# One mask addition over two PSUM banks, and a tile's last sums moved from VectorE to GpSimd and ScalarE

## The chip, the cores and the metric

The kernel runs on the 8 cores of one Trainium2 chip. Every core works on 8 of 64 samples by itself, and nothing is exchanged between cores. The metric is the device time of the slowest core in microseconds.

## What is computed

`x` has 64 samples of 64 rows and 256 channels. Four conditioned layers follow each other. The change lies in the last one, a graph attention with 16 heads of 16 channels over the first 20 rows of each sample (ng = 20), in two directions d:

```python
self_feat = vcq @ W_self.T + b_self
output = self_feat
for d in range(2):
    aff = einsum('bnhd,bmhd->bnhm', qh, kh) / sqrt(16)
    aff = where(cond_adj[:, :, None, :] > 0, aff, NEG) + label_bias[:, :, None, :]
    w = softmax(aff, axis=-1)
    output = output + per_head(w @ kv, Wout[d]) + bout[d]
return exp_v + relu(output)
```

The layers ahead of it are a channel selection (a top half by a score), an attention with conditioned norms, called L1 here, and a linear attention, called L2. The graph attention is L3.

## The kernel before, in words

**Tiling.** A core holds its 512 rows as two groups, g0 and g1, of 256 rows, and each group as two tiles t of 128 rows. Both groups go through the same steps and are interleaved. All five engines run in program order and wait for each other on semaphores. TensorE (PE) multiplies, VectorE (DVE) and ScalarE (ACT) empty PSUM, GpSimd (POOL) reads and writes SBUF only.

**Order of the work.** On each engine a group's steps are a Python generator, and a string in `ORDER` (lines 44 to 49) says whose next step is issued: "0" and "1" for the groups, "p" and "q" for their selections, "a" for side work, "i" for clearing, "j" for the adjacency. An engine that waits in one step does nothing of the next, even if that is ready. A letter whose generator has ended does nothing.

**PSUM.** Each group has four banks A, B, C, D, laid out as two pairs of neighbours, (A, B) and (C, D).

**The L3 stage.** Per group there are four turns u, with tile t = u // 2 and direction d = u % 2. Turn u goes through:

- affinities u on PE (`affinities`, L845), 16 small products into two banks, B and D;
- mask step u on DVE: the mask is added bank by bank (L1212, two instructions of 128x160 into `z3`), then the maximum over 20 is taken, negated (L1216);
- subtraction u on POOL (L375), exponential u on ACT (L526), transposes u on PE (`turn3`, L858, into bank A), copy u on ACT (L529), weighing u on PE (`weigh3`, L872, into bank C);
- division u on DVE (`divide`): the reciprocal of the sums (L1188) and the product (L1191).

Division of d = 0 goes to `att`, of d = 1 to `att1`. After subtraction 1 and 3, POOL adds the layer's own features to `att` ("addition", L381). After divisions 1 and 3 DVE adds `att` to `att1` (L1197), takes the maximum with zero and adds the residual in one instruction (L1199, into `fin`), which SyncE writes out (L281) as l3_fin counts up. Keys are projected into bank B (L541, called by line 814) and values into bank C (`values`, L829); DVE spreads the keys (L1179) and ACT moves the values (L519).

**The order at the end of L3,** spelled out from the strings (a number is u). Before:

```
PE    g1 aff0, values, aff1 | g0 aff3, weigh1, transp2 | g1 transp0 | g0 weigh2 | g1 aff2, weigh0, transp1, aff3, weigh1 | g0 transp3 | g1 transp2, weigh2 | g0 weigh3 | g1 transp3, weigh3
DVE   g1 keys0 | g0 mask2 | g1 keys1, mask0, mask1 | g0 div1, L1197+L1199, mask3, div2 | g1 div0, mask2, div1, L1197+L1199, mask3, div2 | g0 div3, L1197+L1199 | g1 div3, L1197+L1199
POOL  g0 sub2 | g1 sub0, sub1 | g0 sub3, addition1 | g1 addition0, sub2, sub3, addition1
```

**Earlier steps that matter.** In L1, DVE multiplies the labels of the adjacency by a weight vector (`adjacency`, L989), which waits for the DMA of `adj`, and later reduces the products (L995). ACT copies a row of `side_rows` (L413, step "qrow"); SyncE then stores it and loads it back spread over the rows (L272, L275). In L2, PE turns the normalized rows (L577) and projects keys (L541, "2k"), queries (L556, "2q") and values (L556, "2v") of a group; the products after them are `ctx` (L777), y (L787) and the output product (L549).

Of the kernel before, what the change touches and what calls it, by code (L numbers as in the profile page):

```python
# [10 lines left out]
H, D = 16, 16  # L11
# [33 lines left out]
    "act": "ippa0i1a0i0a10101001101a01a0a010a1110i1000100101001101001a100010010101110111010111",  # L45
    "pool": "i00i1ia1a010ai001110001001i0110101010010110a011a11",
    "pe": "pqppqqappqqpqpqa0a01000a111100a010101101001001a101a101011000010100a0010111010010100100010011010011a1111000a10111110110a11",
    "dve": "ppqppqqpqpqa0a0101a10j0a00011011101001011011ja0011000101j1001000100000101010110111100j110101010a11100001111110011",
# [40 lines left out]
def build(nc, a, out):  # L89
    ctx = ExitStack()  # L90
    with ctx:
# [127 lines left out]
        l3_aff l3_z l3_max l3_sub l3_p l3_pt l3_pts l3_av l3_rec l3_o l3_add l3_r l3_fin l3_out ld_x""".split()  # L219
# [66 lines left out]
        def _(pool):  # L286
# [29 lines left out]
            def group(g):  # L316
# [54 lines left out]
                for u in range(4):  # L371
# [4 lines left out]
                    if u % 2 == 1:  # L376
# [4 lines left out]
                        pool.tensor_tensor(att[g][:, t], att[g][:, t], sfb[g][:, t], ALU.add).then_inc(s["l3_add", g], 1)  # L381

# [3 lines left out]
        def _(act):  # L386
# [39 lines left out]
            def group(g):  # L426
# [90 lines left out]
                for h in range(HQ):  # L517
                    at = slice(KEY * h, KEY * h + NG)
                    i = act.activation(vbd3[g][at, :, :, :, h, 0:D].rearrange("p b d q e -> p (b d) q e"),  # L519
                                       C_[at].rearrange("p (x q e) -> p x q e", q=HQ, e=D), ACT.Copy)  # L520
                i.then_inc(s["l3_vbd", g], 1)
                for u in range(4):
# [6 lines left out]
                    act.activation(p3t[g][:, u % 2], A_.rearrange("p (j r) -> p j r", r=P), ACT.Copy).then_inc(s["l3_pts", g], 1)  # L529

# [3 lines left out]
        def _(pe):  # L534
# [132 lines left out]
            def group(g):  # L667
# [145 lines left out]
                for d in range(2):  # L813
                    i = project_t(B_[:, d * KC * GB * NG:(d + 1) * KC * GB * NG], f"L3k{d}", lambda k: sft_b[:, k, :, 0:NG], GB * NG)
# [6 lines left out]
                def values():  # L821
                    o = WEIGHTS.index("L3o0")
                    for b in range(GB):
                        for d in range(2):
                            for k in range(KC):
                                for h in range(HQ):
                                    heads = w[:, o + d, k, :].rearrange("p (q h e) -> p q h e", h=HQ, e=D)[:, :, h, :]
                                    at = (b * 2 + d) * HQ * D
                                    i = pe.matmul(C_[KEY * h:KEY * h + NG, at:at + HQ * D], sft_b[:, k, b, 0:NG], heads,  # L829
# [3 lines left out]
                def affinities(u):  # L833
# [27 lines left out]
                def weigh3(u):  # L861
# [6 lines left out]
                    for j in range(4):  # L868
                        q = (j % 2) * 2 + j // 2
                        for b in range(2):  # L870
                            at = q * HQ * (D + 1)
                            i = pe.matmul(C_[64 * b:64 * b + 64, at:at + HQ * (D + 1)], p3t[g][:, u % 2, j, 64 * b:64 * b + 64],  # L872
# [20 lines left out]
        def _(dve):  # L893
# [134 lines left out]
            def group(g):  # L1028
# [145 lines left out]
                for d in range(2):  # L1174
                    if d == 1:
                        yield
                    for k in range(KC):
                        at = (d * KC + k) * GB * NG
                        i = dve.scalar_tensor_tensor(kbd3[g][:, d, k].rearrange("p h b j -> p h (b j)"), bc(B_[:, at:at + GB * NG], 1, HR),  # L1179
# [109 lines left out]
```

## Time and profile before

| | us |
|---|---|
| median of 4 runs | 137.91 (137.47 to 138.62) |
| the profiled execution's own time | 137.59 |
| its span, slowest core (core 5) | 135.8 |
| spans of the 8 cores | 132.6 to 135.8 |
| busy: PE, DVE, ACT, POOL | 107.6, 101.0, 58.9, 45.8 |

The span runs from the first to the last instruction of one core. The 1.8 us that the profiled time has beyond it lie around the span. A row of the timeline gives its start, its length, engine, line, operation, tiles and, in brackets, how long the engine was idle before it and whom it waited for.

### The profile page before, as it was taken

The numbers are of one execution on the slowest core, as the hardware profiler recorded it, in microseconds if no ns is written. First come the engines' busy times: TensorE is split into PE (matmuls) and PEld (weight loads), VectorE is DVE, ScalarE is ACT, GpSimd is POOL, SyncE is SP. The second block draws the span as 40 slices with busy tenths as digits, with TensorE's granted clock in tenths as the row PEclk, the third lists the DMA queues.
The fourth block names the chain that finished last, engine by engine and source line by source line (L and its number), as shares of the span: only waits on it lengthen the run. The fifth ranks groups of instructions, "written<-read, shape, count | busy, mean of one in ns | idle before, by whom it ended". The sixth has DMA issues, their size and how long they took to land.

```text
span 135.8 us, 3196 instructions; the slowest of 8 cores (132.6 to 135.8 us)
## 1 busy us (share of the span) xinstructions
PE 107.6 (79%) x1268; PEld 85.4 (63%) x1268; DVE 101.0 (74%) x253; ACT 58.9 (43%) x118; POOL 45.8 (34%) x62
## 2 busy tenths in 40 slices
PE   0579995699969999625999777999997999777740
PEld 0578682587836787404887556868885697666520
DVE  0129799996999998858988779886978337558863
ACT  3920003397345894801125508031577425583430
POOL 6000006854000002534448723595025452227230
PEclk9999959999999999995599999999999999999996
DMA  3899999999089400000000000000000000001011
GB/s 82 176 306 273 252 281 278 182 350 396 21 176 212 81 0 2 5 0 0 0 0 0 0 2 0 7 0 0 0 5 0 5 0 0 5 5 39 7 53 63
DMA packets 4879, 11.08 MB, mean 82 GB/s; under 512 B 504, under 2 KB 3448, under 8 KB 4480
## 3 DMA queue, kind: packets, MB, share of 16 engines
q1 hardware_dynamic: 4304, 10.50, 29.0%
q10 hardware_dynamic: 560, 0.38, 1.4%
q8 instruction: 10, 0.16, 0.5%
q14 instruction: 5, 0.04, 0.1%
HBM read 10.33 MB, written 0.55 MB: 80 GB/s over the span
## 4 chain that ended last, share of the span: by engine, by line
PE 37%; DMA 17%; DVE 16%; issue 15%; ACT 8%; POOL 4%; SPq 0%; ACTq 0%; POOLq 0%; DVEq 0%
PE bank L541 14%; DMA sample_rows<-kept 8%; DMA x<-in_x 5%; DMA kept<-side_rows 4%; PE bank L549 4%; DVE probt L925 3%; PE bank L556 3%; PE bank L829 3%; PE bank L577 2%; ACT ht L422 2%; ACT vbd L519 2%; POOL rstd L321 2%; PE bank L845 2%; PE bank L569 2%; POOL x L334 2%
## 5 line engine op out<-in xcount | busy, mean ns | idle before, releaser
L541 PE MATMUL bank<-ht,w 128*128 128x256 f32 x48 | 13.4, 431 | 2.3 <-ACT ht L422 1.4
L321 POOL TENSOR_TENSOR rstd<-mv,neg_half 128x2 f32<-128x2 f32 x8 | 5.8, 731 | 26.2 <-DVE mv L1010 22.4
L541 PEld LDWEIGHTS bank<-ht,w 128*128 128x128 f32 x48 | 9.8, 213 | 4.8 <-ACT ht L422 1.8
L375 POOL TENSOR_TENSOR z<-z,max 128x320 f32<-128x320 f32 x8 | 5.8, 726 | 17.8 <-DVE max L1216 17.6
L334 POOL TENSOR_TENSOR x<-h,sample_rows 128x256 f32<-128x256 f32 x4 | 2.9, 726 | 24.3 <-DVE h L1077 24.3
L541 PE MATMUL bank<-orow,w 128*128 128x80 f32 (+1 forms) x64 | 11.1, 329 | 0.0
L541 PEld LDWEIGHTS bank<-orow,w 128*128 128x128 f32 x64 | 9.4, 191 | 0.8 <-ACT orow L504 0.2
L577 PE MATMUL bank<-ident,z 128*128 128x128 f32 x24 | 4.4, 309 | 5.6 <-DVE z L1016 5.6
L598 PE MATMUL bank<-small,x 128*128 128x2 f32 x16 | 3.7, 352 | 5.8 <-DMA x<-in_x 5.8
L556 PE MATMUL bank<-w,ht 128*128 128x256 f32 x32 | 8.1, 404 | 0.0
L577 PEld LDWEIGHTS bank<-ident,z 128*128 128x128 f32 x24 | 3.0, 152 | 7.2 <-DVE z L1016 6.6
L556 PEld LDWEIGHTS bank<-w,ht 128*128 128x128 f32 x32 | 6.5, 209 | 1.2 <-issue 0.2
L598 PEld LDWEIGHTS bank<-small,x 128*128 128x128 f32 x16 | 3.6, 328 | 5.8 <-DMA small<-in_small 4.6
L872 PE MATMUL bank<-vbd,probt 128*64 128x68 f32 x128 | 5.3, 228 | 1.6 <-ACT probt L529 1.6
L512 ACT ACTIVATE prob<-bank,q0b 128x256 f32<-128x256 f32 x8 | 3.3, 468 | 7.0 <-PE bank L541 7.0
L858 PE MATMUL bank<-ident,z 128*128 128x128 f32 x32 | 5.0, 285 | 1.6 <-ACT z L526 1.5
L529 ACT ACTIVATE probt<-bank 128x512 f32<-128x512 f32 x8 | 4.7, 598 | 3.8 <-PE bank L858 3.8
L405 ACT ACTIVATE vbd<-neg_half 128x1088 f32<-128x1088 f32 (+1 forms) x4 | 6.3, 1563 | 0.0
L1016 DVE TENSOR_SCALAR z<-x,mv,rstd 128x256 f32<-128x256 f32 x12 | 4.4, 411 | 2.4 <-POOL rstd L321 2.4
L1212 DVE TENSOR_TENSOR z<-bank,tmask 128x160 f32<-128x160 f32 x16 | 4.4, 317 | 2.3 <-PE bank L845 2.3
L872 PEld LDWEIGHTS bank<-vbd,probt 128*64 128x64 f32 x128 | 4.3, 136 | 2.8 <-ACT probt L529 2.3
L519 ACT ACTIVATE vbd<-bank 20x512 f32<-20x512 f32 x8 | 4.8, 606 | 2.4 <-PE bank L829 2.3
(168 smaller groups left out, 286.3 us busy)
## 6 DMA issues: line engine op xcount, KB each, us to landing
w<-in_w SPq DMA_DIRECT2D x2, 1024.0 KB, 15.8
w<-in_w SPq DMA_DIRECT2D x1, 1792.0 KB, 26.6
sample_rows<-kept SPq DMA_DIRECT2D x2, 768.0 KB, 9.3
rowvec<-in_rowvec SPq DMA_DIRECT2D x1, 902.0 KB, 13.7
adj<-in_adj SPq DMA_DIRECT2D x1, 880.0 KB, 23.2
first_w<-in_first_w SPq DMA_DIRECT2D x1, 768.0 KB, 16.2
first_w<-in_first_w SPq DMA_DIRECT2D x1, 512.0 KB, 7.7
cond_row<-in_cond SPq DMA_DIRECT2D x2, 256.0 KB, 20.4
```

The lines of the kernel that those rows point to most:

```text
L321: pool.tensor_tensor(rstd[g][:], mv[g][:, :, 1], neg_half[:], ALU.pow).then_inc(s[name + "_rs", g], 1)
L334: pool.tensor_tensor(h1b[g][:, t], h1[g][:, t], bias1_row[:, TG * g + t], ALU.add).then_inc(s[f"l1_hb{t}", g], 1)
L375: pool.tensor_tensor(zz, zz, bc(max3[g][:, u % 2, :], 2, NG), ALU.add).then_inc(s["l3_sub", g], 1)
L405: act.activation(whole, neg_half[:, 0:1].to_broadcast([P, 2176 if tile is vbd3 else 1088]), ACT.Copy, scale=0.0).then_inc(s[cleared, g], 1)
L519: i = act.activation(vbd3[g][at, :, :, :, h, 0:D].rearrange("p b d q e -> p (b d) q e"), C_[at].rearrange("p (x q e) -> p x q e", q=HQ, e= ...
L541: i = pe.matmul(dst[:, mh * n:(mh + 1) * n], W(name, k, mh * P, mh * P + P), rhs(k), start=(k == 0), stop=(k == KC - 1))
L549: i = pe.matmul(dst[:, 0:C], src[:, k, t * P:(t + 1) * P], W(name, k), start=(k == 0), stop=(k == KC - 1))
L556: i = pe.matmul(dst[:, t * C:(t + 1) * C], src[:, k, t * P:(t + 1) * P], W(name, k), start=(k == 0), stop=(k == KC - 1))
L577: i = pe.transpose(dst[:, i_ * P:(i_ + 1) * P], src[:, i_, j * P:(j + 1) * P], ident[:])
L598: i = pe.matmul(B_[:, at:at + 2], x[g][:, t, k * P:(k + 1) * P], mean_of, start=True, stop=True)
L858: i = pe.transpose(A_[:, j * P:(j + 1) * P], zz[:, j * P:(j + 1) * P], ident[:])
L872: i = pe.matmul(C_[64 * b:64 * b + 64, at:at + HQ * (D + 1)], p3t[g][:, u % 2, j, 64 * b:64 * b + 64], vbd3[g][:, 2 * t + b, d, q].rearran ...
```

## The change

1. In L3 banks B and C change roles: the keys' projection and the affinities use C (with D), the values and the weighing use B. C and D are neighbours, so one DVE instruction adds the mask over both, 2 x 8 x 20 elements in each partition.
2. For tile 0, division 1 is written to `fin` instead of `att1`. POOL then adds `att` to it (called sum0 here), ScalarE takes the maximum with zero in place (relu0), and POOL adds the residual (finish0). L1197 and L1199 remain for tile 1 only, and L1199 also waits for finish0. On POOL, sum0 stands ahead of subtraction 2 and finish0 ahead of subtraction 3; on ACT, relu0 stands behind copy 2.
3. All four strings of `ORDER` are new.

```diff
@@ pool, in the loop over u @@
                     if u % 2 == 1:
                         yield
                         t = u // 2
                         pool.wait_ge(s["l3_o", g], 2 * t + 1)
                         pool.wait_ge(*done("l3_sfb", g))
                         pool.tensor_tensor(att[g][:, t], att[g][:, t], sfb[g][:, t], ALU.add).then_inc(s["l3_add", g], 1)
+                        if t == 0:
+                            yield
+                            pool.wait_ge(s["l3_o", g], 2)
+                            pool.wait_ge(s["l3_add", g], 1)
+                            pool.tensor_tensor(fin[g][:, 0], fin[g][:, 0], att[g][:, 0], ALU.add).then_inc(s["l3_r0", g], 1)
+                    elif u == 2:
+                        yield
+                        pool.wait_ge(s["l3_relu", g], 1)
+                        pool.tensor_tensor(fin[g][:, 0], fin[g][:, 0], x3[g][:, 0], ALU.add).then_inc(s["l3_fin", g], 1)
@@ act, behind the copy of turn u @@
+                    if u == 2:
+                        yield
+                        act.wait_ge(s["l3_r0", g], 1)
+                        act.activation(fin[g][:, 0], fin[g][:, 0], ACT.Relu).then_inc(s["l3_relu", g], 1)
@@ dve, divide @@
-                    o = C_[:, 0:H * (D + 1)].rearrange("p (h d) -> p h d", h=H)
+                    o = B_[:, 0:H * (D + 1)].rearrange("p (h d) -> p h d", h=H)
...
-                    dst = att1[g][:] if d else att[g][:, t]
+                    dst = (att[g][:, 0], fin[g][:, 0], att[g][:, 1], att1[g][:])[u]
...
-                    if d == 1:
+                    if u == 3:
                         yield
...
+                        dve.wait_ge(s["l3_fin", g], 1)
+                        dve.scalar_tensor_tensor(fin[g][:, 1], att1[g][:], 0.0, x3[g][:, 1], ALU.max, ALU.add).then_inc(s["l3_fin", g], 1)
@@ dve, mask step @@
-                    for r, bk_ in enumerate((B_, D_)):
-                        at = d * KC * HR * NG
-                        i = dve.tensor_tensor(zz[:, r, :, 0:NG], bk_[:, at:at + KC * HR * NG].rearrange("p (h j) -> p h j", j=NG),
-                                              bc(tmask[:, d, tile0 + t, :], 1, KC * HR), ALU.add)
-                    i.then_inc(s["l3_z", g], 1)
+                    affinity = both[:, :, d * KC * HR * NG:(d + 1) * KC * HR * NG].rearrange("p r (h j) -> p r h j", j=NG)
+                    mask = bc(bc(tmask[:, d, tile0 + t, :], 1, KC * HR), 1, 2)
+                    dve.tensor_tensor(zz[:, :, :, 0:NG], affinity, mask, ALU.add).then_inc(s["l3_z", g], 1)
```

The end of L3 in the new order, spelled out:

```
PE    g1 aff0, values | g0 aff3 | g1 aff1 | g0 weigh1 | g1 transp0, aff2, weigh0 | g0 transp2 | g1 transp1, aff3, weigh1 | g0 weigh2, transp3 | g1 transp2 | g0 weigh3 | g1 weigh2, transp3, weigh3
DVE   g1 keys0, keys1, mask0 | g0 mask2, div1 | g1 mask1 | g0 mask3 | g1 div0, mask2, div1, mask3 | g0 div2, div3 | g1 div2 | g0 L1197+L1199 | g1 div3, L1197+L1199
POOL  g1 sub0 | g0 addition0, sum0, sub2 | g1 sub1, addition0 | g0 finish0, sub3 | g1 sum0, sub2 | g0 addition1 | g1 finish0, sub3, addition1
ACT   g1 exp0, copy0 | g0 exp2 | g1 exp1 | g0 copy2, relu0 | g1 copy1 | g0 exp3 | g1 exp2 | g0 copy3 | g1 copy2, relu0, exp3, copy3
```

Of the earlier steps, the new order moves these: ACT's qrow stands ahead of the clearing of `vbd` and of g1's normalized rows; the labels' product (L989) stands behind g1's first conditioning and behind all of g0's key spreading; the labels' reduction (L995) moves from between g1's sums and its second norm in L2 to a place behind g1's last y step; on PE, g1's 2k and 2q stand ahead of g0's `ctx`, and on DVE g1's `ctx` step 0 stands ahead of g0's s step (L1153), which feeds g0's output product.

## Rows read from the trace of the kernel before

**Rows 1.** The page: busy time of the engines, and two of its lines in 40 slices.

```profile
PE 107.6 (79%) x1268; PEld 85.4 (63%) x1268; DVE 101.0 (74%) x253; ACT 58.9 (43%) x118; POOL 45.8 (34%) x62
...
DVE  0129799996999998858988779886978337558863
...
PEclk9999959999999999995599999999999999999996
```

**Rows 2.** Timeline of DVE in L1 and at its end.

```profile
31.93 1.99 DVE L989 TENSOR_TENSOR adjw<-adj,rowvec 128x1760 f32<-128x1760 int32 x1 [1.15 <-DMA adj<-in_adj]
...
58.47 0.88 DVE L1091 SCALAR_TENSOR_TENSOR x<-z,rstd,x 128x256 f32<-128x256 f32 x2 [0.61 <-POOL rstd L321]
```

**Rows 3.** Timeline of PE, the start of L2.

```profile
61.82 1.12 PE L577 MATMUL bank<-ident,z 128*128 128x128 f32 x4 [3.35 <-DVE z L1016]
63.59 3.78 PE L541 MATMUL bank<-ht,w 128*128 128x256 f32 x8 [0.66 <-ACT ht L467]
...
72.46 2.00 PE L541 MATMUL bank<-ht,w 128*128 128x256 f32 x8 [0.22 <-ACT ht L467]
```

**Rows 4.** Timeline of PE, its longer waits in the rest of L2.

```profile
76.93 1.17 PE L787 MATMUL bank<-kbd,eqt 128*64 128x128 f32 x16 [0.95 <-DVE kbd L1131]
...
80.99 0.76 PE L577 MATMUL bank<-ident,z 128*128 128x128 f32 x4 [0.97 <-DVE z L1016]
...
84.61 0.66 PE L563 MATMUL bank<-ident,ot 128*128 128x128 f32 x4 [0.69 <-ACT ot L478]
```

**Rows 5.** Timeline of PE, the last 21 us of L3.

```profile
115.37 1.98 PE L829 MATMUL bank<-w,orow 128*20 128x64 f32 x128
...
119.29 0.37 PE L845 MATMUL bank<-kbd,prob 64*64 64x80 f32 x8 [1.36 <-issue]
119.58 0.69 PE L872 MATMUL bank<-vbd,probt 128*64 128x68 f32 x16
...
125.15 0.69 PE L872 MATMUL bank<-vbd,probt 128*64 128x68 f32 x16
...
129.87 0.66 PE L858 MATMUL bank<-ident,z 128*128 128x128 f32 x4 [0.82 <-ACT z L526]
```

**Rows 6.** Timeline of DVE, the last 18 us of L3.

```profile
117.86 0.56 DVE L1212 TENSOR_TENSOR z<-bank,tmask 128x160 f32<-128x160 f32 x2 [1.28 <-PE bank L845]
118.45 0.49 DVE L1216 TENSOR_REDUCE max<-z 128x16 f32<-128x320 f32 x1
120.33 0.26 DVE L1188 RECIPROCAL rec<-bank 128x16 f32<-128x16 f32 x1 [1.39 <-PE bank L872]
120.62 0.42 DVE L1191 TENSOR_TENSOR att<-bank,rec 128x256 f32<-128x256 f32 x1
121.08 0.42 DVE L1197 TENSOR_TENSOR att<-att,z 128x256 f32<-128x256 f32 x1
...
121.88 0.55 DVE L1212 TENSOR_TENSOR z<-bank,tmask 128x160 f32<-128x160 f32 x2
...
127.44 0.55 DVE L1212 TENSOR_TENSOR z<-bank,tmask 128x160 f32<-128x160 f32 x2
...
133.16 0.43 DVE L1199 SCALAR_TENSOR_TENSOR q1t<-att,ot 128x256 f32<-128x256 f32 x1
```

**Rows 7.** Timeline of POOL in the same stretch: two additions, the last subtraction.

```profile
123.71 1.41 POOL L381 TENSOR_TENSOR z<-z,x 128x256 f32<-128x256 f32 x2
...
128.59 0.72 POOL L375 TENSOR_TENSOR z<-z,max 128x320 f32<-128x320 f32 x1 [2.61 <-DVE max L1216]
```

**Rows 8.** Timeline of ACT: its last table load, a function over 128x256, the last two steps.

```profile
6.19 1.28 ACT L396 ACT_TABLE_LOAD   x1
...
99.16 0.42 ACT L494 ACTIVATE ht<-q1t 128x256 f32<-128x256 f32 x1
...
129.35 0.47 ACT L526 ACTIVATE z<-z 128x320 f32<-128x320 f32 x1 [1.52 <-POOL z L375]
130.56 0.60 ACT L529 ACTIVATE probt<-bank 128x512 f32<-128x512 f32 x1 [0.74 <-PE bank L858]
```

More of the change, by code:

```diff
@@ L44 @@
 ORDER = {
[L45 to L48, printed above, removed]
+    "act": "pipa0aiii01a100101001101a001011a011010010a0100a1110010001100010011a01111010010101111",
+    "pool": "ii01ia0a1a010i000i111010a00110110010101a10001100110111",
+    "pe": "pqpqpqpapqqpqpaq0a0010a011110001010a110a10a0a10011101010a110001010100001101101100000100010011a010011111010a11101110010111",
+    "dve": "ppqpqpqpqpaq0a0101a0a10j0a001101110100100a11j1100101001011010000110000101011010101j1j00110101011100101111001011",
 }
@@ L218, in build @@
         unit_names = """l1_e l1_max l1_sub l1_p l1_pt l1_pts l1_av l1_rec l1_o
-        l3_aff l3_z l3_max l3_sub l3_p l3_pt l3_pts l3_av l3_rec l3_o l3_add l3_r l3_fin l3_out ld_x""".split()
+        l3_aff l3_z l3_max l3_sub l3_p l3_pt l3_pts l3_av l3_rec l3_o l3_add l3_r0 l3_relu l3_r l3_fin l3_out ld_x""".split()
         names = """held ld_small ld_ident ld_const ld_mask ld_fw0 ld_fw1 ld_w0 ld_w1 ld_w2 ld_row ld_side0 ld_side1 ld_cond ld_adj
@@ L519, in group @@
                     i = act.activation(vbd3[g][at, :, :, :, h, 0:D].rearrange("p b d q e -> p (b d) q e"),
-                                       C_[at].rearrange("p (x q e) -> p x q e", q=HQ, e=D), ACT.Copy)
+                                       B_[at].rearrange("p (x q e) -> p x q e", q=HQ, e=D), ACT.Copy)
                 i.then_inc(s["l3_vbd", g], 1)
@@ L813, in group @@
                 for d in range(2):
-                    i = project_t(B_[:, d * KC * GB * NG:(d + 1) * KC * GB * NG], f"L3k{d}", lambda k: sft_b[:, k, :, 0:NG], GB * NG)
+                    i = project_t(C_[:, d * KC * GB * NG:(d + 1) * KC * GB * NG], f"L3k{d}", lambda k: sft_b[:, k, :, 0:NG], GB * NG)
                 i.then_inc(s["l3_k", g], 1)
@@ L828, in values @@
                                     at = (b * 2 + d) * HQ * D
-                                    i = pe.matmul(C_[KEY * h:KEY * h + NG, at:at + HQ * D], sft_b[:, k, b, 0:NG], heads,
+                                    i = pe.matmul(B_[KEY * h:KEY * h + NG, at:at + HQ * D], sft_b[:, k, b, 0:NG], heads,
                                                   start=(k == 0), stop=(k == KC - 1), tile_position=(0, KEY * h))
@@ L841, in affinities @@
                         for b in range(2):
-                            for r, bk_ in enumerate((B_, D_)):
+                            for r, bk_ in enumerate((C_, D_)):
                                 at = slice(64 * r, 64 * r + 64)
@@ L871, in weigh3 @@
                             at = q * HQ * (D + 1)
-                            i = pe.matmul(C_[64 * b:64 * b + 64, at:at + HQ * (D + 1)], p3t[g][:, u % 2, j, 64 * b:64 * b + 64],
+                            i = pe.matmul(B_[64 * b:64 * b + 64, at:at + HQ * (D + 1)], p3t[g][:, u % 2, j, 64 * b:64 * b + 64],
                                           vbd3[g][:, 2 * t + b, d, q].rearrange("p h d -> p (h d)"), start=True, stop=True)
@@ L1178, in group @@
                         at = (d * KC + k) * GB * NG
-                        i = dve.scalar_tensor_tensor(kbd3[g][:, d, k].rearrange("p h b j -> p h (b j)"), bc(B_[:, at:at + GB * NG], 1, HR),
+                        i = dve.scalar_tensor_tensor(kbd3[g][:, d, k].rearrange("p h b j -> p h (b j)"), bc(C_[:, at:at + GB * NG], 1, HR),
                                                      V(f"L3bk{d}", k), bc(mask_r, 2, GB * NG),
```

10 lines of the change are left out of this document (4 added, 6 removed).

## The prediction, made before the changed kernel was run

> **What bounds the kernel now.** I read the page first. PE is busy for 107.6 us of the span and DVE for 101.0 us, and the slices show that neither bounds it alone: DVE is full up to slice 17, some 58 us, and then falls to five to eight tenths while PE is full [rows 1]. So a microsecond taken from DVE is worth something in the first part and must be shown to be worth something in the second, where the change lies. The timelines of the engines tell the rest. In L1 DVE runs back to back and loses 1.15 us to the DMA of the adjacency [rows 2]. At the start of L2 PE waits 3.35 us for the normalized rows, after which its clock is granted at half: the two slices of 5 are the lower level, 1.2 GHz, and eight products take 3.78 us that take 2.00 us later at the upper level, 2.4 GHz [rows 1, 3]. From there to the last values PE has only short waits, of which the largest are 0.95, 0.97 and 0.69 us [rows 4].
>
> In the last stage DVE waits more than it works: before g1's mask 1 it idles 1.28 us for PE, before g0's division 1 it idles 1.39 us [rows 6], and PE itself stands 1.36 us without a visible cause ("issue") in the affinities behind g1's values [rows 5]. What ends last is a relay. g1's weighing 1 ends at 125.84 [rows 5]; then come division 1, the two instructions of the first tile, g1's mask 3 at 127.44 [rows 6], subtraction 3 at 128.59 [rows 7], exponential, transposes, copy [rows 5, 8], weighing 3, division 3 and the last sum, which ends at 133.16 + 0.43 = 133.59 [rows 6]. From the start of subtraction 3 to that end are 5.00 us that the change leaves as they are, and from the end of weighing 1 to it 7.75 us.
>
> **The mask over both banks.** Sixteen instructions become eight. Two of 160 columns take 0.55 us together [rows 6]. The trace has no addition over two banks with 320 columns: from below it can't beat the 0.49 us that the maximum over the same 320 needs by more than the noise, from above the pair bounds it unless the step from bank to bank costs extra [rows 6]. I take 0.49, so 0.06 us each. Seven of the eight lie beside DVE's waits; on the path is the last, −0.05 us (bounds −0.15 and +0.15).
>
> **The two instructions of tile 0 on DVE.** They hold DVE from 121.08 to 121.88 [rows 6], 0.80 us, and as much for g1: 1.60 us of DVE. g0's pair is worth nothing, since division 1 already waited for PE. g1's pair stands on the relay before mask 3. It goes, but what comes in its place is longer, and mask 3 is no longer what the end hangs on.
>
> **The three new steps per group.** On POOL a sum over 128x256 has the price of its neighbours, 0.72 us, or 0.70 from start to start (two in 1.41) [rows 7]; relu0 on ACT is priced by the function over 128x256 between two SBUF tiles, 0.42 us [rows 8]. Twice 2 x 0.70 on POOL and 0.42 on ACT would be covered by the idle time of both engines, if they did not stand in order ahead of what the end needs. They do. sum0 waits for division 1 and stands ahead of subtraction 2, which in the kernel before needs only mask 2. finish0 waits for relu0, relu0 stands behind copy 2, and subtraction 3 stands behind finish0. So subtraction 3 of a group can't start until division 1, sum0, subtraction 2, exponential 2, transposes 2, copy 2, relu0 and finish0 have run one after the other. Beside the rows, from the end of g1's weighing 1: 0.05 to wake DVE, reciprocal and product 0.71 (120.33 to 121.04 [rows 6]); sum0 starts at 0.81, subtraction 2 at 1.51 and ends at 2.23 [rows 7]; exponential 0.04 + 0.47 to 2.74, transposes 0.04 + 0.66 to 3.44, copy 0.02 + 0.60 to 4.06, relu0 to 4.48 [rows 5, 8]; finish0 starts at 4.53, subtraction 3 at 5.23, and 5.00 later it is over: 10.23 us. The kernel before needs 7.75. **The chain is 2.5 us longer** (2.0 to 3.0, for 0.05 on each of ten steps).
>
> On ACT, relu0 shares the table question. Copies, Identity, Tanh and Exp all run behind one load at 6.19 us [rows 8], so I cost relu0 at no load. The Trainium skill (ScalarE: Activation LUTs, Table sets: the hidden batching unit) says that cheap functions, relu among them, are in every table set; no row here shows a Relu, but that Copy and Identity need no load of their own agrees with it. By that rule the load is 0; were it wrong, the rival on loads below would be the result.
>
> **When g1's weighing 1 ends.** Up to the end of g1's values at 117.35 [rows 5] PE has the same products before it in both orders and hardly waits. The 1.36 us behind 24 small products of affinities I leave where they are, as many instructions of PE precede them. g0's weighing 1 then ends at 120.27 as before, and g0's division 1 at 121.04 [rows 5, 6]. New is what stands behind it on DVE: g1's mask 1, which ran at 117.86 beside the stall [rows 6], now comes at 120.96 and is done at 122.0. POOL meanwhile does g0's sum0 (to 121.8) and g0's subtraction 2 (122.5), then g1's subtraction 1 (123.2); exponential 1 ends at 123.7, transposes 1 at 124.4. ACT does g0's copy 2 and relu0 before g1's copy 1, which ends at 125.3, and weighing 1 at 126.0, against 125.84: **+0.15 us** (−1.4 if the stall goes, +0.5 if another queue slips). So the wait that g1's mask 1 now has for g0's division 1 eats the time that PE's order might have won, and ACT, POOL and PE behind it wait too.
>
> **The parts ahead of L3.** DVE gains the 1.15 us of the adjacency [rows 2], since its product now comes behind more of the key spreading, at about 32.4 us, when the DMA has landed. Followed through the order, PE and ACT become late by then in the output products of L1, and 0.45 us of lead is left when g0's sums start, at about 58.0 instead of 58.47 [rows 2]. **−0.45 us** (0 to −1.15). The earlier qrow starts the store and reload of the side rows some 5 us sooner; DVE takes them up well after they land in the kernel before already, so this is 0.
>
> In L2 the set of products between g0's turn (61.82) and g0's first affinities is the same in both orders, so what changes is PE's idle time and its clock. Before, the idle time there is 0.66 + 0.22 [rows 3] + 0.95 + 0.97 + 0.69 [rows 4] = 3.5 us. For the new order I count, step by step with these durations, 0.65 before 2k, 0.75 before g0's y, 0.7 before its second turn, 1.8 before its output product (three steps of DVE stand ahead of the s step that feeds it, two of them g1's), and 0.9 around the turn of L3's features: 4.8, an estimate, or +1.3. The clock can pay it back: if it stays up, 2k is 1.78 us shorter [rows 3], of which DVE's next norm would let about 1.0 pass, and the turn ahead of it 0.5. The shift lies between −1.5 and +1.3; I take the middle, **0**, because the waits before and behind the turn are as long as in the kernel before, while the last 1.8 is the least sure of the gaps.
>
> **The sum.** −0.45 + 0 − 0.05 + 0.15 + 2.5 = +2.15 us on the profiled execution's 137.59 us: 139.7 us. That execution lies 0.3 us under the median of the runs, 137.91. About 1% of the latter, 1.4 us, is what a measurement of this kernel can tell from no change, so slower by over 1% begins at 139.3 and faster at 136.5. The forecast's own range is 138.6 to 141.0.
>
> **The rivals.** First, DVE as the bound of the last stage, so that the end comes sooner: mask 3 of both groups would come earlier by what DVE loses, 1.6 + 0.5 = 2.1 us, and the time would be 135.5 us. For it speaks that DVE is at 74% and that g1's pair stood on the relay; against it, DVE's waits of 1.28 and 1.39 us for PE [rows 6], and that subtraction 3 now hangs on finish0. It decides if g1's copy 2 is done before mask 3. Second, a lead ahead of L3 that pays for the longer chain: with the whole 1.15 us of the adjacency, the clock up and half of the stall gone, 1.15 + 1.5 + 0.7 = 3.35 us less in place of my 0.3: 136.7 us; with half of it, 138.3. For it speaks that the late part of L1 and the wait before g0's turn decide the clock, and both move; against it, that PE idles longer in the new L2 order. Third, that Relu isn't in the loaded table: each relu0 brings a load of 1.28 us, and one back for the exponential, 2.56 us on the path for g1 [rows 8]: 142.3 us. Against it, one load serves four functions.
>
> **Chances.** Forecast 0.61, of which 0.05 ends under 139.3; DVE as the bound 0.12, all of it faster by over 1%; the lead 0.24, of which 0.02 is faster and 0.22 within 1%; the table 0.03. Faster 0.14, within 1% 0.27, slower 0.59. The range from 136.5 to 141.2 leaves out the first rival, the table and the upper end of the forecast, together under 0.2.
>
> **What would show it.** In the changed profile g1's subtraction 2 starts right behind g1's sum0, not behind its mask 2, and g1's subtraction 3 right behind finish0; from the end of g1's weighing 1 to the last L1199 are 10.2 us. DVE's L1212 comes eight times, near 0.49 us. L989 has no DMA wait. No table load stands by relu0. The forecast is wrong if weighing 1 of g1 ends before 123.5, which would mean a lead that I don't see, or if POOL's steps there don't stand back to back.

## The result, and the profile after

| | before | after |
|---|---|---|
| median on the same chip | 137.99 (10 runs) | 142.8 (6 runs) |
| ratio, 95% interval | | 1.0355 [1.0311, 1.0399] |
| profiled execution, own time | 137.59 | 143.11 |
| its span, slowest core | 135.8 (core 5) | 140.9 (core 1) |
| spans of the 8 cores | 132.6 to 135.8 | 135.8 to 140.9 |

In some executions of these kernels one die is disturbed and the time is several per cent longer; those are left out of all times below, so that some kernels have one or two runs left, and one has none.

The change is slower by 3.55%, 4.8 us. The forecast was 139.7 us, 1.8 above the median of before, with 141.2 as the upper end. The direction and the longer chain hold, the size doesn't.

Lines after the change are 13 higher on PE and DVE: the labels' product is L1002 (L989 before), the mask addition L1225 (L1212 before), the last sums L1209 and L1212 (L1197 and L1199 before), the division L1201 and L1204, transposes L871, weighing L885. On POOL sum0 is L386 and finish0 L390; on ACT the exponential is L535, the copy L538, relu0 L542. The page of after, three of its lines:

```profile
span 140.9 us, 3191 instructions; the slowest of 8 cores (135.8 to 140.9 us)
...
PE 111.5 (79%) x1268; PEld 87.9 (62%) x1268; DVE 100.8 (72%) x241; ACT 58.5 (42%) x119; POOL 48.0 (34%) x66
...
PEclk9999955699999999975799999999999999959985
```

DVE lost twelve instructions and has no less busy time, 100.8 us against 101.0 [rows 1], which is the first sign that something else on it became longer. PE has 3.9 us more in the same 1268 products, and the clock's row falls near the end, in the slice of 5 at 123 to 127 us, where that of before stays at 9 [rows 1].

To see where the time went I cut each core's span at three marks. The **first stretch** (the head; the expectations also say the stretch ahead of L3) goes from g0's first sums on DVE to the start of the norm with which g0's L2 begins ("its second norm"); the **middle** from there to the end of g1's values on PE; the **last stage** (the tail) from there to the end of the last L1212. The marks of after, the timeline of DVE on core 1, with what lies between the marks of the first stretch:

```profile
19.90 0.75 DVE L1018 BATCH_NORM_STATS2 stats<-x 128x6 f32<-128x256 f32 x2
...
28.45 1.41 DVE L1065 SCALAR_TENSOR_TENSOR kbd<-bank,small 128x512 f32<-128x512 f32 x2 [0.90 <-PE bank L554]
29.77 1.94 DVE L983 TENSOR_SCALAR bv<-small 128x2 f32<-128x2 f32 x1
31.63 0.15 DVE L984 TENSOR_SCALAR q0b<-small 128x2 f32<-128x2 f32 x1
31.70 1.25 DVE L985 TENSOR_SCALAR q0b<-small 128x2 f32<-128x2 f32 x1
...
35.18 1.98 DVE L1002 TENSOR_TENSOR adjw<-adj,rowvec 128x1760 f32<-128x1760 int32 x1
...
63.00 0.73 DVE L1029 TENSOR_SCALAR z<-x,mv,rstd 128x256 f32<-128x256 f32 x2 [0.80 <-POOL rstd L321]
```

| slowest core, us | before, core 5 | after, core 1 | difference | forecast |
|---|---|---|---|---|
| start of the first sums | 19.30 | 19.90 | +0.60 | 0 |
| first stretch | 42.05 | 43.10 | +1.05 | −0.45 |
| middle | 56.00 | 56.22 | +0.22 | 0 |
| last stage | 16.24 | 19.49 | +3.25 | +2.60 |
| around the span, and rounding | | | +0.40 | 0 |
| **sum, own time** | 137.59 | 143.11 | **+5.52** | **+2.15** |

The largest miss is in the first stretch. The labels' product L1002 has no wait for the DMA any more on this core, as forecast (cores 2 and 6 still wait 0.39 and 0.34 us). But ahead of it stand three instructions over two columns, L983 to L985, which prepare biases ("q0b's step"). The new string of DVE moved them there; before, they stood behind the product and took 0.48 to 0.50 us, added up, on every core. Here they take 3.34. Beside them, the timeline of POOL on the same core: L314 makes the output's bias row, L329 the sum of x and a row.

```profile
28.10 1.27 POOL L329 TENSOR_TENSOR x1b<-x,rowvec 128x512 f32<-128x512 f32 x1
29.33 2.36 POOL L314 TENSOR_TENSOR outb_row<-cond_row,rowvec 128x1024 f32<-128x1024 f32 x1
31.65 1.27 POOL L329 TENSOR_TENSOR x1b<-x,rowvec 128x512 f32<-128x512 f32 x1
```

L314 ends at 31.69 and L983 at 31.71; the second L329 ends at 32.92 and L985 at 32.95. DVE's operations end with POOL's, not by their own size: each seems to wait for the whole instruction that it meets. On core 0 the three slip between two sums of POOL (27.09 to 27.20) and take 0.16 us each:

```profile
27.02 0.16 DVE L983 TENSOR_SCALAR bv<-small 128x2 f32<-128x2 f32 x1
27.09 0.16 DVE L984 TENSOR_SCALAR q0b<-small 128x2 f32<-128x2 f32 x1
27.16 0.16 DVE L985 TENSOR_SCALAR q0b<-small 128x2 f32<-128x2 f32 x1
```

Of the eight cores five have 2.65 to 3.74 us there and a first stretch of 41.86 to 44.00; three have 0.48 to 0.55 and 40.87 to 41.31 (before: 40.93 to 42.05, median 41.94). The Trainium skill (SBUF — State Buffer, SBUF: two separate sides) says that VectorE, in a two-port mode or with two SBUF inputs, and GpSimd share one pair of ports as an exclusive lock that whoever starts first holds for its whole instruction. The coinciding ends on core 1 agree with it; in which mode q0b's operations, with one input each, ran, no run here shows.

The kernel before had such a meeting too, in another place. DVE and POOL on its core 5, where L957 and L958 make the second rows of `side_rows`:

```profile
25.81 1.11 DVE L957 SCALAR_TENSOR_TENSOR side_rows<-orow,side 32x512 f32<-32x512 f32 x1
26.95 1.38 DVE L958 TENSOR_TENSOR side_rows<-orow,side_rows 32x256 f32<-32x256 f32 x1
```

```profile
25.65 0.72 POOL L311 TENSOR_TENSOR bout<-rowvec 128x256 f32<-128x256 f32 x1
26.33 1.72 POOL L329 TENSOR_TENSOR x1b<-x,rowvec 128x512 f32<-128x512 f32 x1
```

The two take 2.49 us here and 2.49 to 2.61 on the eight cores; after, they take 1.09 on seven and 1.51 on one. So the new order ends one meeting of DVE with POOL's sums, worth 1.4 us of DVE, and begins another.

The last stage is the relay that was forecast. Timeline of DVE on core 1, from g1's division 1:

```profile
128.46 0.26 DVE L1201 RECIPROCAL rec<-bank 128x16 f32<-128x16 f32 x1 [1.58 <-PE bank L885]
128.76 0.42 DVE L1204 TENSOR_TENSOR q1t<-bank,rec 128x256 f32<-128x256 f32 x1
129.10 0.48 DVE L1225 TENSOR_TENSOR z<-bank,tmask 128x320 f32<-128x320 f32 x1
129.61 0.49 DVE L1227 TENSOR_REDUCE max<-z 128x16 f32<-128x320 f32 x1
...
137.08 0.26 DVE L1201 RECIPROCAL rec<-bank 128x16 f32<-128x16 f32 x1 [1.62 <-PE bank L885]
137.37 0.42 DVE L1204 TENSOR_TENSOR att<-bank,rec 128x256 f32<-128x256 f32 x1
137.83 0.42 DVE L1209 TENSOR_TENSOR att<-att,z 128x256 f32<-128x256 f32 x1
138.29 0.42 DVE L1212 SCALAR_TENSOR_TENSOR q1t<-att,ot 128x256 f32<-128x256 f32 x1
```

POOL in the same time (sum0, subtraction 2, g0's addition, finish0, subtraction 3), and ACT (exponential 2, copy 2 as the second of two L538, relu0, exponential 3, copy 3):

```profile
129.26 0.72 POOL L386 TENSOR_TENSOR q1t<-q1t,z 128x256 f32<-128x256 f32 x1 [0.59 <-DVE q1t L1204]
129.94 0.72 POOL L375 TENSOR_TENSOR z<-z,max 128x320 f32<-128x320 f32 x1
130.80 0.73 POOL L381 TENSOR_TENSOR z<-z,x 128x256 f32<-128x256 f32 x1
132.90 0.73 POOL L390 TENSOR_TENSOR q1t<-q1t,ot 128x256 f32<-128x256 f32 x1 [1.37 <-ACT q1t L542]
133.58 0.72 POOL L375 TENSOR_TENSOR z<-z,max 128x320 f32<-128x320 f32 x1
```

```profile
130.70 0.47 ACT L535 ACTIVATE z<-z 128x320 f32<-128x320 f32 x1 [1.53 <-POOL z L375]
131.08 0.58 ACT L538 ACTIVATE probt<-bank 128x512 f32<-128x512 f32 x1
131.92 0.60 ACT L538 ACTIVATE probt<-bank 128x512 f32<-128x512 f32 x1 [0.26 <-PE bank L871]
132.41 0.41 ACT L542 ACTIVATE q1t<-q1t 128x256 f32<-128x256 f32 x1
134.34 0.47 ACT L535 ACTIVATE z<-z 128x320 f32<-128x320 f32 x1 [1.52 <-POOL z L375]
135.56 0.60 ACT L538 ACTIVATE probt<-bank 128x512 f32<-128x512 f32 x1 [0.74 <-PE bank L871]
```

g1's mask 3 is done at 130.10, and subtraction 3, which needs only that, starts at 133.58: 3.5 us in which it stands behind finish0. Before, it started 0.07 us behind its mask [rows 6, 7]. From the end of weighing 1, 0.05 us ahead of 128.46, to the end at 138.71 are 10.30 us (10.16 to 11.11 on the eight cores).

What is over 2.5 in the last stage lies ahead of that. PE's clock on core 1, as windows (busy time and instructions of PE, PEld, DVE, ACT, POOL, then the granted clock):

```profile
120.00:123.00 3.00, 1.65 (x28) 1.18 (x27) 0.85 (x3) 2.21 (x5) 0.09 (x1) 1.00 0.03 5
123.00:126.00 3.00, 2.72 (x36) 2.42 (x37) 2.32 (x7) 1.54 (x3) 2.01 (x3) 0.50 0.00 0
126.00:129.00 3.00, 2.42 (x54) 1.95 (x52) 1.35 (x4) 1.69 (x4) 2.13 (x3) 0.94 0.03 11
```

and the timeline of PE there:

```profile
121.07 0.37 PE L858 MATMUL bank<-kbd,prob 64*64 64x80 f32 x8 [1.27 <-issue]
121.37 0.69 PE L885 MATMUL bank<-vbd,probt 128*64 128x68 f32 x16
...
124.02 1.17 PE L885 MATMUL bank<-vbd,probt 128*64 128x68 f32 x16
125.13 1.69 PE L871 MATMUL bank<-ident,z 128*128 128x128 f32 x8
```

Between 123 and 126 the clock is at its lower level, 1.2 GHz: sixteen products of a weighing take 1.17 us instead of 0.69. Core 2 keeps the upper level in its corresponding stretches:

```profile
116.00:119.00 3.00, 1.65 (x28) 1.17 (x27) 1.07 (x3) 2.21 (x5) 0.31 (x1) 1.00 0.02 5
119.00:122.00 3.00, 2.51 (x44) 1.81 (x47) 2.86 (x8) 2.18 (x5) 2.51 (x4) 1.00 0.00 0
```

Its last stage is the shortest of all, 18.42 us; the seven others have 19.02 to 19.60. Before, all eight had 15.69 to 16.25.

**A finer ruler for the last stage.** PE's stall without a visible cause behind g1's values ("issue") differs by core in every kernel: before it is 0.81, 1.08 or 1.36 us. A core's last stage less this stall is nearly a constant before, 14.88 to 14.90 us on all eight. After, it is 17.38 on core 2 and 18.06 to 18.87 on the others. Two of the kernels below, with q0b's step back and with L314 moved, keep this stage as it is after the change. Of the 24 cores of the three, the 5 with a mean granted clock of 0.97 to 0.99 in the stage have 17.37 to 17.39, and the 19 with 0.79 to 0.89 have 17.77 to 18.87. So with the clock up the stage is 2.5 us longer than before, and the lower clock takes 0.4 to 1.5 more. The experiments are read with this ruler.

### The profile page after: what moved, and what is told of

It reads as the page before. It is cut to its first block, busy times and chain, and to the rows that moved or that the text cites. A ratio compares the mean times of both kernels' runs of the same rounds, so it can differ in the third digit from the quotient of the medians.

```text
span 140.9 us, 3191 instructions; the slowest of 8 cores (135.8 to 140.9 us)
## 1 busy us (share of the span) xinstructions
PE 111.5 (79%) x1268; PEld 87.9 (62%) x1268; DVE 100.8 (72%) x241; ACT 58.5 (42%) x119; POOL 48.0 (34%) x66
## 4 chain that ended last, share of the span: by engine, by line
PE 42%; DMA 18%; issue 14%; DVE 13%; ACT 5%; POOL 4%; SPq 0%; ACTq 0%; POOLq 0%; DVEq 0%
PE bank L554 11%; DMA sample_rows<-kept 7%; DMA kept<-side_rows 6%; PE bank L569 5%; DMA x<-in_x 5%; PE bank L562 4%; DVE probt L938 3%; PE bank L885 3%; PE bank L842 3%; PE bank L590 2%; PE bank L858 2%; PE bank L871 2%; ACT vbd L528 2%; PE bank L800 2%; POOL x L334 2%
## 5 line engine op out<-in xcount | busy, mean ns | idle before, releaser
L554 PEld LDWEIGHTS bank<-ht,w 128*128 128x128 f32 x48 | 10.5, 227 | 4.6 <-ACT ht L476 1.1
L1201 DVE RECIPROCAL rec<-bank 128x16 f32<-128x16 f32 x8 | 2.1, 257 | 9.7 <-PE bank L885 9.6
L871 PE MATMUL bank<-ident,z 128*128 128x128 f32 x32 | 5.6, 310 | 4.2 <-ACT z L535 4.2
L871 PEld LDWEIGHTS bank<-ident,z 128*128 128x128 f32 x32 | 4.0, 158 | 5.3 <-ACT z L535 5.1
L885 PE MATMUL bank<-vbd,probt 128*64 128x68 f32 x128 | 6.0, 244 | 1.2 <-ACT probt L538 1.2
L569 PEld LDWEIGHTS bank<-w,ht 128*128 128x128 f32 x32 | 5.8, 190 | 0.9 <-issue 0.2
L885 PEld LDWEIGHTS bank<-vbd,probt 128*64 128x64 f32 x128 | 4.8, 149 | 2.4 <-ACT probt L538 1.9
L535 ACT ACTIVATE z<-z 128x320 f32<-128x320 f32 x8 | 3.8, 472 | 5.9 <-POOL z L375 5.9
L1065 DVE SCALAR_TENSOR_TENSOR kbd<-bank,small 128x512 f32<-128x512 f32 x8 | 5.5, 743 | 0.9 <-PE bank L554 0.9
L590 PE MATMUL bank<-ident,z 128*128 128x128 f32 x24 | 4.8, 333 | 1.6 <-DVE z L1029 1.6
```

Of the source, the lines that this page charges most:

```text
L554: i = pe.matmul(dst[:, mh * n:(mh + 1) * n], W(name, k, mh * P, mh * P + P), rhs(k), start=(k == 0), stop=(k == KC - 1))
L569: i = pe.matmul(dst[:, t * C:(t + 1) * C], src[:, k, t * P:(t + 1) * P], W(name, k), start=(k == 0), stop=(k == KC - 1))
L590: i = pe.transpose(dst[:, i_ * P:(i_ + 1) * P], src[:, i_, j * P:(j + 1) * P], ident[:])
L871: i = pe.transpose(A_[:, j * P:(j + 1) * P], zz[:, j * P:(j + 1) * P], ident[:])
L885: i = pe.matmul(B_[64 * b:64 * b + 64, at:at + HQ * (D + 1)], p3t[g][:, u % 2, j, 64 * b:64 * b + 64], vbd3[g][:, 2 * t + b, d, q].rearran ...
```

## The experiments

My theory after the result: there are two losses, q0b's step against POOL's sums (first stretch), and POOL's order of subtraction behind sum and finish (last stage). The rival: the new strings lose time in some other place as well. Strings are shown by the letters around the edit. The times, each beside the kernel before on the same chip:

| kernel | runs | median us | over before |
|---|---|---|---|
| the changed kernel | 6 | 142.8 | +4.8 |
| q0b's step back | 2 | 141.1 (140.4, 141.9) | +4.3 |
| L314 moved on POOL | 1 | 141.6 | +4.3 |
| subtraction 3 ahead of finish0 | 1 | 140.3 | +3.3 |
| both subtractions ahead | 1 | 140.3 | +3.2 |
| both subtractions ahead, q0b's step back | 5 | 137.8 | +0.9 |
| the same and a third edit | 12 | 137.4 | +0.4 |
| mask alone, old strings | 1 | 135.9 | −1.2 |
| mask and product, old strings | 10 | 136.9 | −0.05 |
| all of it in the old turns, product moved | 9 | 136.0 | −1.0 |
| all of it in the old turns | 10 | 136.3 | −1.0 |

**q0b's step back behind the product** (twice the same edit of the changed kernel).

```diff
-    "dve": "...paq0a0101a0a10j0a0011...",
+    "dve": "...paq0a0101a010ja0a0011...",
```

> The changed kernel with one step of VectorE put back: the three additions to small vectors (q0b) come behind the labels' product, as in the kernel before, instead of ahead of g1's conditioning. Theory A (GpSimd blocks them: beside its long sums these three took 2.6 to 3.7 us on five of eight cores, 0.5 us on the other three): 0.5 us on every core, the labels' product up to 2.9 us sooner on the slow cores, 143.1 falls to about 140.0 us. Rival B (the loss ahead of L3 comes from the clock of TensorE or another part of the new order): the three take 0.5 us, but the time stays above 142.0.

The first has no time, only a trace in which the step takes 0.45 to 0.48 us on all eight cores. The second:

> The changed kernel with one edit, q0b's step of VectorE back behind the labels' product, for a time that the first run of it didn't give. By the stages: the stretch ahead of L3 40.9 to 41.9 us on every core instead of up to 44.0, the last stage 19.3 us as in the changed kernel. Theory A (the collision of q0b's step with GpSimd's sums costs the slowest core what it costs its stretch, 1 to 2 us): 141.0 to 142.0. Theory B (the slowest core is slow for other reasons, so the collision is nearly free): within 0.5 us of the changed kernel's 143.1.

The step takes 0.45 to 0.48 on every core, the first stretch 40.91 to 41.93, the last stage 18.62 to 19.60: the collision is gone, and no first stretch is over 42 us. But the middle is 57.3 us on five cores, where the changed kernel's median is 56.26. The longest first stretch and middle together fall from 100.24 (core 3) to 99.23. The 141.1 us lie in theory A's range, but the kernel before had 136.8 beside it and 138.0 beside the changed kernel: that is +4.3 against +4.8, from two runs 1.5 us apart, which decides neither for A nor for B.

**POOL's subtractions ahead of the new steps** (the changed kernel).

```diff
 g1 and g0, order of POOL's steps behind addition 0
-sum0, subtraction 2, finish0, subtraction 3, addition 1
+subtraction 2, sum0, subtraction 3, finish0, addition 1
```

> The changed kernel with GpSimd's steps in another order: subtraction 2 ahead of sum0, subtraction 3 ahead of finish0; strings and all other engines as they are. Theory A (the end is longer by the chain sum0, subtraction 2, copy 2, relu0, finish0, subtraction 3): from the end of g1's weighing 1 to the last sum 8.3 us instead of 10.3, time 141.1 us. Rival B (the end is longer because g1's mask 1 stands behind g0's division 1, or by the lower clock there): the stretch stays near 10 us and the time at 143.

Measured: last stage 15.94 to 16.90, median 15.95, against 19.32. From the end of g1's weighing 1 to the last sum are 8.07 to 8.08 us on all eight cores, so theory A holds for the chain. The stage is 3.4 us shorter where 2.5 had been counted, as the clock fell on fewer cores: less the stall, the seven cores with a mean clock of 0.96 or more in the stage have 14.74 to 14.98, 2.4 to 2.6 less than core 2 after the change, and the one with 0.90 has 16.16. The time is +3.2, one run. q0b's step still takes 2.7 to 3.8 us on seven cores, and first stretch and middle together reach 100.52.

**Only subtraction 3 ahead of finish0,** subtraction 2 left behind sum0.

```diff
-sum0, subtraction 2, finish0, subtraction 3, addition 1
+sum0, subtraction 2, subtraction 3, finish0, addition 1
```

> The changed kernel with half of the edit of e2_pool_order: on GpSimd subtraction 3 ahead of finish0, while sum0 stays ahead of subtraction 2. From the end of g1's values to the last sum the changed kernel needs 18.4 to 19.6 us, e2_pool_order 15.95. If the wait for finish0 carries the loss, this run is at 16.5; if the wait of subtraction 2 for sum0 carries it, at 18 or more. I expect 16.7, 141.0 us beside 143.1.

Measured: last stage 16.49 to 18.63, median 17.74, so 1.6 us of the 3.4 are gone and more is left than expected. At an equal clock the two places part like this: the three cores with a mean clock of 1.00 have 15.74 or 15.75 less the stall, between 17.38 and the 14.74 to 14.98 above. Subtraction 3's place costs 1.6 us and subtraction 2's 0.8 to 1.0, and both have to be mended. The single time, +3.3, can't be told from the +3.2 above.

**Both edits together** (twice the same kernel; the second has an interval).

> Both edits in one kernel. If the two losses are independent and are the whole difference, the gains add: 143.1 - 3.1 - 2.0 = 138.0 us, the time of the kernel before. If a third loss is there, it stays above 139.5.

> The changed kernel with both edits: q0b's step of VectorE behind the labels' product, and GpSimd's subtractions 2 and 3 ahead of sum0 and finish0. If the collision and the chain are the whole of the loss: 137.0 to 138.2, no different from the kernel before by more than 0.5%. If the new turns lose something else: 139 or more.

Measured: +0.1 us (one run), then +0.9 (five runs), ratio 1.0051 [1.0006, 1.0096]; last stage 15.94 to 16.95, q0b's step 0.45 to 0.48, first stretch and middle together at most 99.12. So the two losses are 3.9 of the 4.8 us, and q0b's step, which alone brought 0.5, brings 2.3 on top of the subtractions (one run there against five here). The rest is the rival's: the first stretch has a median of 41.14, 0.8 below the kernel before, and the middle one of 56.86, 0.84 above. Together they have 98.03, and 98.05 before. But no core need give its lead back: cores 5 and 6 have a first stretch of 40.9 and a middle of 56.25 and 56.27. What the traces show is that the new turns are slower in L2 at an equal clock. Sorted by the mean granted clock in the middle, 24 cores of three kernels in the old turns (before; mask and product; all of it) have medians of 56.54, 56.19 and 55.23 us at 0.93, 0.94 and 0.95, and 56 cores of seven kernels in the new turns 57.30, 56.69 and 56.27; at 0.98 and 0.99 these still have 56.21 to 56.23. The ranges at one clock don't overlap, and the new turns are 0.5 to 1.0 us longer. The longest first stretch and middle of a core, 99.12, is 0.9 above that of before, 98.22; the time is 0.9 longer as well, but the slowest core of this execution is another one, so that may be chance.

**One thing moved on POOL instead of DVE:** L314 behind g1's L329 instead of ahead of it, q0b's step where the change put it.

```diff
-    "pool": "ii01ia0a1a010i000i...",
+    "pool": "ii01ia01a0a10i000i...",
```

> The changed kernel with one thing moved: GpSimd's 2.36 us sum of the output's bias row (L314) stands behind g0's bias sum instead of ahead of the sum of x and the row (L329); VectorE's string is the changed one, so q0b's step stays where the change put it. Theory A (VectorE's small operations wait for the whole of the GpSimd instruction that they meet, whatever they are): only L329's 1.27 us is left to meet, so q0b's three operations take 0.5 to 1.5 us in all on every core instead of up to 3.7, the stretch ahead of L3 is 40.9 to 41.8 us on every core instead of up to 44.0, and the time is 1 to 2 us below the changed kernel's, near 141.5. Theory B (q0b's operations are long for a reason of their own, their data or a transfer beside them): they keep 2.6 to 3.7 us on most cores and the time stays within 0.5 us of the changed kernel's. The chain of the last stage is untouched: 19.3 us.

Measured: +4.3 us (one run); the step takes 1.63 to 1.91 us on five cores, whose first stretch is 40.75 to 40.79, and 2.86 to 3.48 on three, with 43.05 to 43.09. All eight are over what theory A had said, and only three are where theory B wanted most. The trace tells why: L314 now follows right behind L329. On core 5, DVE:

```profile
28.15 1.00 DVE L983 TENSOR_SCALAR bv<-small 128x2 f32<-128x2 f32 x1
29.06 0.15 DVE L984 TENSOR_SCALAR q0b<-small 128x2 f32<-128x2 f32 x1
29.13 2.33 DVE L985 TENSOR_SCALAR q0b<-small 128x2 f32<-128x2 f32 x1
```

and POOL:

```profile
26.63 2.49 POOL L329 TENSOR_TENSOR x1b<-x,rowvec 128x512 f32<-128x512 f32 x2
29.08 2.35 POOL L314 TENSOR_TENSOR outb_row<-cond_row,rowvec 128x1024 f32<-128x1024 f32 x1
```

L329 ends at 29.12 and L983 at 29.15, L314 at 31.43 and L985 at 31.46. The instruction that is stretched has changed, and the rule hasn't: what meets a sum of POOL ends 0.03 us behind it. A cause in the data of L983 itself would have kept L983 the long one. The expectation's numbers missed, since moving a sum by one place only moved the collision.

What a collision costs goes by its end and not by its length. In the traces of four kernels (the changed one, this one, and the two with subtractions moved and q0b's step left where the change put it) the step takes over 1 us on 24 cores, and on all 24 the first stretch ends 30.03 to 30.06 us behind the step's last operation. Where that ends 10.7 us after the first sums, with L329 here, the first stretch is 40.8, no more than without a collision; where it ends at 11.8 or 11.9 with L314, it is 41.9; at 13.0 with the last of the three sums, 43.1.

**The mask alone,** on the kernel before: banks swapped, one addition, old strings.

```diff
-                    for r, bk_ in enumerate((B_, D_)):
...
+                    dve.tensor_tensor(zz[:, :, :, 0:NG], affinity, mask, ALU.add).then_inc(s["l3_z", g], 1)
```

> The kernel before with its own strings and the first part of the change alone: banks B and C swapped in L3, one addition over both banks. Prediction's term: 0.48 us in place of 0.55 per mask step, seven of eight beside waits, so 138.0 less 0.05 us, no measurable change. Rival: the step from bank to bank or the other bank roles cost or gain over 1 us.

Measured: −1.2 us (one run, so no verdict). In the trace, of another execution with 138.1 us: last stage 15.48 to 16.05, median 15.50 against 15.96. Part of that is the stall, which is 0.81 us on five cores here and on three before. On core 5, PE:

```profile
116.67 0.37 PE L845 MATMUL bank<-kbd,prob 64*64 64x80 f32 x8 [0.81 <-issue]
```

where the kernel before has 1.36 [rows 5]. Less the stall the last stage is 14.67 to 14.71 against 14.88 to 14.90: the mask is worth 0.20 us. Each addition takes 0.48 or 0.49 instead of 0.55, as forecast, but three of them lie on the relay, not one: g0's mask 3 and g1's mask 2 stand in the row of DVE that runs back to back from g0's division 1 on [rows 6], and g1's affinities 3 wait for that mask.

**The mask and the labels' product,** old strings but for one letter; q0b's step stays far from POOL's sums.

```diff
-    "dve": "...a0a0101a10j0a000...",
+    "dve": "...a0a0101a100ja000...",
```

> The kernel before with one addition over both banks (as e4_mask_only) and the labels' product moved behind g0's second key spreading on VectorE, so that it no longer waits for its DMA. Theory: from g0's first statistics to its second norm 40.9 us as in e3_both instead of 41.9, and 15.5 us from g1's values to the end as in e4_mask_only instead of 16.0, so 1.2 to 1.5 us less than the kernel before. Rival: the lead is lost before L3 and only 0.4 is left.

Measured: ratio 0.9999 [0.9964, 1.0034]. The first stretch is 40.8 to 41.0 on five cores and 41.8 to 42.0 on three, and the product waits for the DMA on none, where seven cores of before wait 0.32 to 1.15 us. Yet the slowest core isn't sooner, and the 1.2 to 1.5 us that were expected are missed. The shorter first stretch of the five can't be put down to the product's place either: with the mask alone, and the product in its old place, four cores have 40.8 to 41.0.

**All of the change's work in the old turns,** with the product moved and then without; sum0, relu0 and finish0 as in the change, POOL's subtractions ahead of them.

```diff
-    "dve": "...a0a0101a100ja000...",
+    "dve": "...a0a0101a10j0a000...",
```

> e6_mask_labels with the other part of the change: tile 0's last sums on GpSimd and ScalarE, but in the strings of the kernel before and with subtraction 2 ahead of sum0 and subtraction 3 ahead of finish0. Theory (VectorE's pair stood on the relay ahead of g1's mask 3): 0.8 us less than e6_mask_labels, 14.7 us from g1's values to the end. Rival (moved sums are worth nothing, another wait takes their place): the same as e6_mask_labels within 0.3 us.

> The two things that the change's first words name, and nothing of its moves: the mask in one addition over both banks, and tile 0's sums and its maximum with zero on GpSimd and ScalarE, in the turns of the kernel before (the labels' product stays where it was), with GpSimd's subtractions 2 and 3 ahead of sum0 and finish0. If the product's place is worth nothing: last stage 14.7 us, stretch ahead of L3 41.9 us as before, time about 136.6 as the version with the product moved, 0.5 to 1.0% below the kernel before. If the product's place is worth its 1.15 us of waiting: the time is 137.3 to 137.8, no better than before.

Measured: ratio 0.9942 [0.9899, 0.9984] with the product moved, 0.9947 [0.9905, 0.9988] without. Both beat the kernel before by half a per cent, and so the changed kernel by some 4% (1.0355 over 0.9947). The last stage less the stall is 13.79 to 13.87: 0.85 us below the mask alone, which is what DVE's pair of tile 0, 0.80 us [rows 6], is worth once nothing waits for its substitutes. The second kernel's POOL on core 5 shows it:

```profile
127.06 0.73 POOL L391 TENSOR_TENSOR q1t<-q1t,z 128x256 f32<-128x256 f32 x1 [0.70 <-DVE q1t L1212]
127.98 0.73 POOL L374 TENSOR_TENSOR z<-z,max 128x320 f32<-128x320 f32 x1 [0.19 <-DVE max L1235]
128.66 0.73 POOL L396 TENSOR_TENSOR q1t<-q1t,ot 128x256 f32<-128x256 f32 x1
```

Subtraction 3 (L374) now waits for its mask (L1235) and for nothing else, and finish0 (L396) follows it. The product's place changes nothing that these intervals show.

**A third edit on top of both:** POOL takes g1's subtraction 3 ahead of g0's addition 1.

```diff
-    "pool": "...10001100110111",
+    "pool": "...10001100111011",
```

> e3_both with one more letter moved: on GpSimd g1's subtraction 3 ahead of g0's addition 1, for which it waited 1.3 us after its maximum in e3_both. Theory: from g1's values to the end 14.7 us instead of 15.95, and 1.2 us less than e3_both's 137.1. Rival: the end then hangs on g0's last sum or on ScalarE's relu0, and under 0.5 us are gained.

Measured: ratio 1.0040 [1.0005, 1.0075]; last stage 15.13 to 16.39, median 15.2, shorter by the 0.73 us of the addition. The time is 0.5 us nearer to before and not the 1.2 that was expected. The middle's median is 56.73, and the new turns don't reach the old ones.

## Why the prediction was wrong, point by point

- **The chain of tile 0 (+2.5): right.** 10.30 us against 10.23, in the order of steps that was written down, with subtraction 2 right behind sum0 and subtraction 3 right behind finish0. Taking the subtractions ahead brought these 10.30 us to 8.07, and the last stage alone is more than half of the slowdown.
- **The parts ahead of L3 (−0.45): wrong, and the failed step.** It followed the labels' product, which did lose its wait, and nothing else on DVE's string there. The same string put q0b's three small operations beside POOL's sums, 2.86 us more on core 1, and no term was counted for them; in the kernel before they stood where POOL had none of these sums. Nor was one counted for the meeting that went, 1.40 us less. Instead of −0.45 the slowest core got +1.05; with the step moved back the time fell by 0.5 us alone and by 2.3 on top of the mended chain (the first from two runs, the second from one against five). Even without the collision no lead came of it: with both edits the first stretch is 0.8 shorter and the middle 0.84 longer, by the medians. This miss is 1.50 us. Without it the sum is 141.6, still above 141.2, so it isn't the whole of the failure: the lower clock in the last stage, the later start and the time around the span have the rest.
- **When g1's weighing 1 ends (+0.15): too small.** From the end of g1's values it is 9.19 us on core 1 against 8.49 on core 5 before, +0.70. The order of the steps was as described; the clock at its lower level from 123 to 126 wasn't. The stall of 1.36 was left as it is, and is 1.27 there. On core 2, whose clock stays up, the last stage less the stall grew by 2.49, near the forecast sum of 2.6; on the seven others by 3.2 to 4.0. That the clock makes this difference is read from the 24 cores side by side, and no run set the clock apart from the rest.
- **L2 (0): +0.22 on the slowest core, but not 0 by itself.** At an equal clock the new turns take 0.5 to 1.0 us more there, inside the bounds of −1.5 to +1.3 and on the side that the idle times had spoken for. The slowest core of after hides it, as its mean clock in the middle is 0.95 and that of the slowest before 0.94. The clock falls there in both kernels, as the slices of 7, 5 and 7 from 70 to 81 us and the two slices of 5 before [rows 1] show.
- **The mask (−0.05): mis-sized, 0.20,** as three additions lie on the relay.
- **No load for relu0: right.** It takes 0.41 us with no load beside it, and the rival on loads falls.
- **DVE as the bound: not here.** DVE waits 1.58 and 1.62 us for PE ahead of g1's divisions 1 and 3. The gain that this rival counted on is in the change all the same, 1.05 us of the last stage with the mask, as the old turns showed; the order of POOL hid it.
- **A lead that pays for the chain: fell.** Cores 0, 2 and 6 did have a first stretch 0.6 to 1.1 us under the median of before, and their middle was 0.6 to 1.1 us over that of before, 56.02.
- **Not counted at all:** the slowest core started its first sums 0.60 us later, and 0.4 us lie around the span. Both differ by execution and core.

**What stays open.** Which wait of the new turns costs the 0.5 to 1.0 us in L2, and why the first stretch falls near 40.9 or 41.9 on cores without a collision too. Nor does any run tell what sets PE's stall, or why core 2 alone kept its clock after the change, as its PE was busy for 1.65 us of the 3 us ahead of the critical stretch, like core 1's.

## What to carry to other kernels

When a string of turns is new, price every step that it moves against what runs beside it on the other engines, the smallest too: three operations of 0.16 us became 3.3. A new step that is off the path must not stand in program order ahead of one that is on it; list, for each engine, what waits behind the new step, and put it behind that. And test the parts of a change apart from its new order: here the idea was worth 0.5% and the order of steps that came with it, on POOL and in the strings, cost 4%.

## What the runs showed of the hardware

- A VectorE operation over 128x2 between SBUF tiles ended 0.02 to 0.03 us behind the GpSimd sum that it met, whatever its own length (0.16 us alone, 1.94 and 2.33 us beside L314). GpSimd's sums kept their 1.27 and 2.36 us beside these; beside L957 and L958 in the kernel before, L329 took 1.72 instead of 1.27.
- VectorE's operations with two SBUF inputs were stretched too, by less: on core 1 of after, g0's last sums L1209 and L1212 beside POOL took 0.65 and 0.84 us, and g1's, without POOL, 0.42 each; L958 took 1.38 beside L329 and 0.41 without it. The labels' product took 2.44 and 2.95 us on cores 0 and 6, which q0b's collision had missed, instead of 1.98.
- PE's stall behind the values takes one of a few lengths by core (0.81, 1.08, 1.36 us in the kernel before), and the core's last stage carries it in full.
